# Softmax of the last two batches in turns, and the last pair's end in two halves

## The diff under test

Groups 12 to 15 now are batch 6 heads 0 to 3, batch 7 heads 0 to 3, batch 6 heads 4 to 7, batch 7 heads 4 to 7. The first half of the division of the last pair waits for two groups only and not for four. Norm, normalising (dl2), transposes (dlt), logits and routing (dll) of the last pair go in two halves of four tiles, and each expert tile waits for its own half. The planner's table of lengths is updated slightly, and its table of priorities is replaced. In the first stage one wait is added ahead of an2.

```diff
@@ -51,6 +51,17 @@
     return 2 if i == PAIRS - 1 else 1
 
 
+def group(n):
+
+    b, k = divmod(n, 2)
+    return (2 * PAIRS - 2 + k, b - (2 * PAIRS - 2)) if n >= 4 * (PAIRS - 1) else (b, k)
+
+
+def same_rows(n):
+
+    return n - 3 if n == 4 * (PAIRS - 1) + 1 else n - 4
+
+
 LENGTH = {
     ('PE', 'pc'): 1.84, ('DVE', 'pc'): 0.44, ('PE', 'pm'): 2.0, ('ACT', 'pm'): 1.01, ('DVE', 'pvw'): 2.25,
     ('POOL', 'pk'): 8.3, ('DVE', 'an1'): 2.4, ('POOL', 'an1'): 1.78, ('DVE', 'an2'): 2.12, ('POOL', 'anx'): 2.91,
@@ -61,29 +72,30 @@
...
 LATENCY = {
     ('SP', 'bxl', 'PE', 'bxt'): 4.5, ('SP', 'cst', 'PE', 's1'): 8.5,
 }
 HOP = 0.1
 URGENCY = {
-    'an2': -80, 'anx': 40, 'aot': 10, 'apk': 10, 'bcb': -40, 'bcm': -160, 'bga': -40, 'bgt': 20, 'blm': -20,
-    'bn1': -10, 'bn3': 20, 'bn4': -80, 'btr': -10, 'bw': -10, 'bxl': 20, 'byo': 10, 'ckp': 20, 'cn2': -10, 'cn3': -40,
-    'cn4': -80, 'cpt': -20, 'cpv': 10, 'cst': 80, 'cto': 20, 'dl': 40, 'dlg': -10, 'dn1': -20, 'dn2': -40, 'ds': -10,
-    'dst': -40, 'dtr': -40, 'dw': -80, 'ex': 40, 'fin': 20, 'mt': 40, 'mtc': 10, 'pk': 160, 'pm': -10,
+    'akx': 160, 'an2': 20, 'anm': 80, 'apk': -160, 'atr': -40, 'bcm': 160, 'bgb': 20, 'bn3': 80, 'bn4': -160,
+    'brk': -10, 'btr': -10, 'byo': 160, 'ckp': -20, 'cn1': -80, 'cn2': 160, 'cn3': 10, 'cn4': -40, 'cpt': 40,
+    'cst': -160, 'cto': 20, 'dl2': 10, 'dlg': 80, 'dn1': 20, 'dn2': -160, 'ds': -40, 'dw': -80, 'dy': 80, 'ex': 40,
+    'fil': 20, 'fin': 80, 'ldv': 20, 'mt': 10, 'pc': -80, 'pv': -10, 'pvo': 80, 'pvw': -40,
 }
-NEAR = 0.1
+NEAR = 0
 
 
 def plan():
@@ -225,29 +237,29 @@
             op(SP, "cto", b, 0, .6, of(POOL, "cpt", b), ring(b, SP, "cst", b - 1, lag=8.0))
             op(SP, "cst", b, 0, 4.0, of(SP, "cto", b, lag=4.5), ring(b > 1, PE, "s2", 4 * (2 * b - 3) + NC - 1, 3),
                ring(not b, SP, "ckp"))
-            for h in range(H1):
-                n, gr = H1 * b + h, 2 * b + h // 4
+        for gr in range(4 * p, 4 * p + 4):
+            b = group(gr)[0]
+            for n in range(4 * gr, 4 * gr + 4):
                 for k in range(2):
                     op(PE, "s1", n, k, .55, of(SP, "cst", b, lag=7.5), take="pair")
                     op(DVE, "mx", n, k, 1.24, of(PE, "s1", n, k), ring(gr > 1, DVE, "msp", gr - 2), give=("s1", n, k))
-                if h % 4 == 3:
-                    op(DVE, "msp", gr, 0, 2.2, of(DVE, "mx", n, 1), ring(gr > 1, PE, "mt", gr - 2))
-                    op(PE, "mt", gr, 0, .5, of(DVE, "msp", gr), take="pair")
-                    op(ACT, "mt", gr, 0, .5, of(PE, "mt", gr), ring(gr > 3, PE, "s2", 4 * (gr - 4) + NC - 1, 3),
-                       give=("mt", gr, 0))
-                    op(DVE, "mtc", gr, 0, .7, of(ACT, "mt", gr))
-                    for c in range(NC):
-                        u = NC * gr + c
-                        for x in range(4):
-                            op(PE, "s2", u, x, .26, of(DVE, "mtc", gr), take="one")
-                            op(ACT, "ex", u, x, .62, of(PE, "s2", u, x), ring(u > 1, PE, "pv", (u - 2) // NC, (u - 2) % NC),
-                               of(DVE, "apr", PAIRS - 1), give=("s2", u, x))
-                        op(PE, "pv", gr, c, 1.1, of(ACT, "ex", u, 3), of(DVE, "cpv", b),
-                           ring(c == 0 and gr, ACT, "pvo", gr - 1))
-                    op(ACT, "pvo", gr, 0, .65, of(PE, "pv", gr, NC - 1), ring(gr % 4 == 0 and gr, PE, "fin", p - 1, 1))
+            op(DVE, "msp", gr, 0, 2.2, of(DVE, "mx", n, 1), ring(gr > 1, PE, "mt", gr - 2))
+            op(PE, "mt", gr, 0, .5, of(DVE, "msp", gr), take="pair")
+            op(ACT, "mt", gr, 0, .5, of(PE, "mt", gr), ring(gr > 3, PE, "s2", 4 * same_rows(gr) + NC - 1, 3),
+               give=("mt", gr, 0))
+            op(DVE, "mtc", gr, 0, .7, of(ACT, "mt", gr))
+            for c in range(NC):
+                u = NC * gr + c
+                for x in range(4):
+                    op(PE, "s2", u, x, .26, of(DVE, "mtc", gr), take="one")
+                    op(ACT, "ex", u, x, .62, of(PE, "s2", u, x), ring(u > 1, PE, "pv", (u - 2) // NC, (u - 2) % NC),
+                       of(DVE, "apr", PAIRS - 1), give=("s2", u, x))
+                op(PE, "pv", gr, c, 1.1, of(ACT, "ex", u, 3), of(DVE, "cpv", b),
+                   ring(c == 0 and gr, ACT, "pvo", gr - 1))
+            op(ACT, "pvo", gr, 0, .65, of(PE, "pv", gr, NC - 1), ring(gr % 4 == 0 and gr, PE, "fin", p - 1, 1))
         fin = "fil" if p == PAIRS - 1 else "fin"
         for k in range(2):
-            op(PE, fin, p, k, 1.1, of(ACT, "pvo", 4 * p + 3), take="pair")
+            op(PE, fin, p, k, 1.1, of(ACT, "pvo", 4 * p + (1 + 2 * k if fin == "fil" else 3)), take="pair")
             op(DVE, fin, p, k, 1.35 if fin == "fin" else 2.6, of(PE, fin, p, k), ring(p, POOL, "fin", p - 1),
                of(DVE, "bcb", PAIRS - 1), give=(fin, p, k))
         if fin == "fin":
@@ -258,20 +270,28 @@
         i = p
         if i < PAIRS - 1:
             norm("dn1", i, of(POOL, "fin", i), ring(i, DVE, "dn2", i - 1))
+            op(DVE, "dn2", i, 0, 2.2, of(POOL, "dn1", i), ring(i, PE, "dtr", i - 1))
+            op(PE, "dtr", i, 0, 1.1, of(DVE, "dn2", i), take="pair")
+            op(ACT, "dtr", i, 0, 2.0, of(PE, "dtr", i), ring(i > 1, PE, "dx", i - 2, NT - 1), ring(i > 1, PE, "dlg", i - 2), give=("dtr", i, 0))
+            op(PE, "dlg", i, 0, 1.95, of(ACT, "dtr", i), take="pair")
+            op(DVE, "dlg", i, 0, 1.3, of(PE, "dlg", i), give=("dlg", i, 0))
         else:
-            own_norm("en1", 0, of(DVE, "fil", i, 1), of(DVE, "dn2", i - 1))
-        op(DVE, "dn2", i, 0, 2.2, of(POOL, "dn1", i) if i < PAIRS - 1 else of(POOL, "en1", lag=.1), ring(i, PE, "dtr", i - 1))
-        op(PE, "dtr", i, 0, 1.1, of(DVE, "dn2", i), take="pair")
-        op(ACT, "dtr", i, 0, 2.0, of(PE, "dtr", i), ring(i > 1, PE, "dx", i - 2, NT - 1), ring(i > 1, PE, "dlg", i - 2), give=("dtr", i, 0))
-        op(PE, "dlg", i, 0, 1.95, of(ACT, "dtr", i), take="pair")
-        op(DVE, "dlg", i, 0, 1.3, of(PE, "dlg", i), give=("dlg", i, 0))
+            for k in range(2):
+                op(DVE, "en1", 0, k, 1.6, of(DVE, "fil", i, k), of(DVE, "dn2", i - 1))
+                op(POOL, "en1", 0, k, 1.2, of(DVE, "en1", 0, k, lag=.1))
+                op(DVE, "dl2", i, k, 1.4, of(POOL, "en1", 0, k, lag=.1), of(PE, "dtr", i - 1))
+                op(PE, "dlt", i, k, .55, of(DVE, "dl2", i, k), take="one")
+                op(ACT, "dlt", i, k, 1.0, of(PE, "dlt", i, k), of(PE, "dx", i - 2, NT - 1), of(PE, "dlg", i - 2), give=("dlt", i, k))
+                op(PE, "dll", i, k, 1.0, of(ACT, "dlt", i, k), take="one")
+                op(DVE, "dll", i, k, .9, of(PE, "dll", i, k), give=("dll", i, k))
         for j in range(NT):
-            op(PE, "dx", i, j, 1.8, of(PE, "dlg", i), of(DVE, "dw"), take="pair")
+            logits, k = ("dll", j // 4) if i == PAIRS - 1 else ("dlg", 0)
+            op(PE, "dx", i, j, 1.8, of(PE, logits, i, k), of(DVE, "dw"), take="pair")
             if on_pool(i, j):
-                op(DVE, "dx", i, j, 1.24, of(PE, "dx", i, j), of(DVE, "dlg", i), summed_on_pool((i, j), 3), give=("dx", i, j))
+                op(DVE, "dx", i, j, 1.24, of(PE, "dx", i, j), of(DVE, logits, i, k), summed_on_pool((i, j), 3), give=("dx", i, j))
                 op(POOL, "dx", i, j, 2.3, of(DVE, "dx", i, j), ring(i, DVE, "ds", i - 1, halves(i - 1) - 1))
             else:
-                op(DVE, "dy", i, j, 2.0, of(PE, "dx", i, j), of(DVE, "dlg", i), ring(i, DVE, "ds", i - 1, halves(i - 1) - 1),
+                op(DVE, "dy", i, j, 2.0, of(PE, "dx", i, j), of(DVE, logits, i, k), ring(i, DVE, "ds", i - 1, halves(i - 1) - 1),
                    give=("dx", i, j))
         for k in range(halves(i)):
             z = NT * (k + 1) // halves(i) - 1
@@ -713,6 +733,10 @@
                     n = NORMS.index(kind)
                     s, m, d = st[:, n], mom[:, n], rstd[:, n]
                     p.wait_ge(stats_ready[kind], i + 1)
+                    if kind == "en1":
+                        p.wait_ge(stats_ready[kind], j + 1)
+                        tt(d[:, 4 * j:4 * j + 4], d[:, 4 * j:4 * j + 4], mhalf[:, 0:4], ALU.pow).then_inc(rstd_ready[kind], 1)
+                        continue
                     if kind in OWN_NORMS:
                         tt(d, d, mhalf[:, :], ALU.pow).then_inc(rstd_ready[kind], 1)
                         continue
...
@@ -899,10 +923,10 @@
                         nc.scalar.activation(terms[:, t, 0, :], ps[:, 512 * t:512 * t + 512], ACT.Identity,
                                              bias=bqk[:, t:t + 1]).then_inc(c_t1, 1)
                 if kind == "mt":
-                    b, h = i // 2, i % 2
+                    b, h = group(i)
                     a.wait_ge(c_mt, i + 1)
                     if i >= 4:
-                        a.wait_ge(c_s2x, 16 * (i - 3))
+                        a.wait_ge(c_s2x, 16 * (same_rows(i) + 1))
```

(85 more changed lines are left out.)

## What the kernel has to compute

```python
mod = (silu(L1_c) @ L1_wmod).reshape(8, 6, 1, -1)
sa, ca, ga, sb, cb, gb = (mod[:, k] for k in range(6))   # ga, gb kept off zero
h = layernorm(x) * (1 + ca) + sa
# attention, 8 heads of 16; v has 128 features per head, summed over heads in the reshape
xn = layernorm(h) * gamma + beta
q, k, v = heads(xn @ Wq + bq), heads(xn @ Wk + bk), heads(xn @ Wv + bv)
p = softmax(q @ k.T / sqrt(16))
att = p @ v
x = x + ga * att.reshape(S, B, D, H).sum(axis=-1).reshape(B, S, D)
# routing to one expert of eight, computed densely by the kernel
h = layernorm(x) * (1 + cb) + sb
chosen = argmax(h @ gate_w.T)
x = x + gb * (h + expert_w[chosen] @ h)
```

## Where the time went without the edit

| what | value |
|---|---|
| median of 3 runs | 710.96 us (709.32 to 713.96) |
| profiled execution, its own time | 712.1 us |
| span of the profile | 710.3 us |
| TensorE busy | 630.6 us, 89% |
| VectorE busy | 518.5 us, 73% |
| ScalarE busy | 376.7 us, 53% |
| GpSimd busy | 331.0 us, 47% |
| load of an operand stack, from issue to landing | 7.5 us, 56 of them |
| last softmax matmul (line 1494) starts | 641.0 us |

### Its profile

How to read it: one execution, slowest core, us unless ns; L and a number is a source line. 1 busy time by engine, 2 the same in 40 slices (tenths; PEclk the granted TensorE clock), 3 DMA queues, 4 the chain that set the end, 5 groups by cost and what they waited for, 6 DMA issues and landing times. The chain is left out here.

```text
span 710.3 us, 11766 instructions
## 1 busy us (share of the span) xinstructions
PE 630.6 (89%) x3791; PEld 390.8 (55%) x3791; DVE 518.5 (73%) x1283; ACT 376.7 (53%) x848; POOL 331.0 (47%) x374
## 2 busy tenths in 40 slices
PE   8987887999799889898888998999899999997884
PEld 4656557998799789776653722332322333444341
DVE  6586947465477965344788678999998897588977
ACT  2342047568846567554378775776577569041010
POOL 5122386065568577777103445443231110869534
PEclk9999999999999999999899999999999999999899
DMA  8200436588878889899951525351525500010111
GB/s 337 92 1 1 126 112 203 153 274 277 261 234 257 264 279 299 286 277 333 265 186 61 105 90 104 89 90 54 81 69 111 83 7 1 0 30 0 31 30 30
DMA packets 40316, 99.18 MB, mean 140 GB/s; under 512 B 6352, under 2 KB 17424, under 8 KB 38720
## 3 DMA queue, kind: packets, MB, share of 16 engines
q1 hardware_dynamic: 35728, 89.71, 43.6%
q0 software_dynamic: 4096, 8.40, 3.6%
q10 hardware_dynamic: 432, 0.34, 0.2%
HBM read 76.20 MB, written 22.02 MB: 138 GB/s over the span
## 5 line engine op out<-in xcount | busy, mean ns | idle before, releaser
L913 ACT ACTIVATE bufa<-PS 128x512 f32<-128x512 f32 x256 | 134.9, 604 | 71.7 <-PE PS L1484 40.0
L1211 DVE TENSOR_REDUCE mxs<-PS 128x2 f32<-128x1024 f32 x128 | 150.8, 1219 | 28.5 <-PE PS L1469 27.8
L872 ACT ACTIVATE bufb<-PS,bufb 128x128 f32<-128x128 f32 x368 | 103.6, 377 | 63.7 <-PE PS L1435 63.3
L1435 PE MATMUL PS<-bufb 128*128 128x128 f32 x736 | 100.1, 283 | 9.5 <-DMA bufb<-in_experts_dram 7.1
L1443 PE MATMUL PS<-bufb 128*128 128x128 f32 x736 | 99.9, 281 | 5.4 <-ACT bufb L872 5.3
L1435 PEld LDWEIGHTS PS<-bufb 128*128 128x128 f32 x736 | 92.1, 196 | 16.5 <-issue 11.4
L1443 PEld LDWEIGHTS PS<-bufb 128*128 128x128 f32 x736 | 91.4, 194 | 11.1 <-ACT bufb L872 7.6
L751 POOL DMA_INDIRECT slots_in<-bufb x64 | 65.4, 1022 | 64.0 <-DVE bufb L1157 45.5
L1484 PE MATMUL PS<-stk 108*128 108x512 bf16 x256 | 83.4, 383 | 7.6 <-ACT bufa L913 4.5
L1469 PE MATMUL PS<-stk 96*128 96x512 bf16 x256 | 76.7, 387 | 5.7 <-DVE mxs L1211 4.7
L762 POOL DMA_INDIRECT bufb<-slots_out,bufb x64 | 62.8, 981 | 34.3 <-issue 29.9
(11 more groups left out here) (251 smaller groups left out, 959.2 us busy)
## 6 DMA issues: line engine op xcount, KB each, us to landing
bufb<-in_experts_dram SPq DMA_DIRECT2D x92, 514.0 KB, 5.0
stk<-split SPq DMA_DIRECT2D x56, 128.0 KB, 7.5
slots_out<-bufb SPq DMA_DIRECT2D x24, 256.0 KB
split<-terms SPq DMA_DIRECT2D x8, 768.0 KB
bufb<-slots_in SPq DMA_DIRECT2D x20, 256.0 KB, 3.4
slots_in<-hb SPq DMA_DIRECT2D x2, 1536.0 KB, 9.6
stk<-split SPq DMA_DIRECT2D x8, 384.0 KB, 4.6
X<-in_x_dram SPq DMA_DIRECT2D x4, 512.0 KB, 7.1
```

Of the source, the lines that this page charges most:

```text
L872: last = nc.scalar.activation(hs[:, n % HR, fc, :], ps[:, P * fc:P * fc + P], ACT.Gelu_apprx_tanh, bias=ws[:, n % WR, F + fc:F + fc + 1])
L913: nc.scalar.activation(probs[:, i % PR, j, :], psum("s2", i, j), ACT.Exp, scale=DH1 ** -0.5)\
L1211: nc.vector.tensor_reduce(mxs[:, gr % 2, 2 * j:2 * j + 2, h], psum("s1", i, j).rearrange("p (c n) -> p c n", c=2), axis=AX.X, op=ALU.max)\
L1435: last = nc.tensor.matmul(ps[:, P * fc:P * fc + P], ws[:, n % WR, P * fc:P * fc + P], xq[:, q % 2, P * x:P * x + P], start=True, stop=True)
```

## On the chip

Slower: a run takes 1.9% more time than it did.

The changed kernel takes 726.98 us (median of 10 runs, 722.46 to 730.15), the kernel before 712.75 us (10 runs, 709.32 to 717.77). The ratio is 1.0192, with a 95% interval of 1.0157 to 1.0227: slower by about 14 us. The profiled execution has a span of 720.3 us against 710.3 us. It was among the fastest of its kernel (722.09 us, against a median of 726.98), so the two traces show 10 of the 14 us.

What follows compares the result with a forecast made beforehand. The prediction took the kernel, where the change acts, as held by VectorE first and TensorE second. 6 and 3 us back against 2 us more gave net -7 us, for 704 us, with 694 to 714 us to hold 8 times in 10.

Steps and rivals of the forecast that it cites:

- the new table of priorities: Reorders instructions of all stages; may move the first 600 us by several us either way, widening the range more than moving its centre.
- The hand-over at the end: Before the last pair's experts: transposes at 678.26, copy, logits until 683.22 us; second half's runs beside first half's expert tiles.
- held by VectorE first: Where the change acts, 600 to 705 us: VectorE busy 84.8 us of 105, TensorE, named second, 88.0.
- 6 us of VectorE's idle time behind 640 us: From 640 to 705 us VectorE idles 2.5, 2.0 and 4.3 us; 6 of these 8.8 us come back.
- 3 us from 600 to 640 us: VectorE idles 11.5 us in this stretch; 3 us come back, since ready half-tiles fill gaps.
- doubled small operations: Small operations of norm and routing, such as the 1.01 us sum of moments, are issued twice: 2 us more.
- net 7 us: Sum for the end: 6 and 3 us of VectorE idle time back, against 2 us more for operations issued twice.
- The named way to the other side: Scores wait for two demoted operand-stack loads, 7.5 us each: costs 15 us against 7 given back, about 719 us.

## Looking back

### Why the prediction was wrong

Softmax goes through 16 groups of four heads, 0 to 15, of which 12 to 15 are the last pair's. The prediction was 704 us, and the kernel took 726.98 us against 712.75 us before.

**The main cause, which the prediction gave no direction.** It treated the new table of priorities as something that moves the first 600 us "either way" and widens the range, and put it at nothing in the sum. In fact the order of instructions ahead of the last pair carries the whole loss of 14 us. With that order put back to the old one, and turns, halves and new priorities kept, the kernel took 712.99 us against 716.22 us before in the same comparison (ratio 0.9966, 0.9929 to 1.0004). With the old order up to group 8 only, and the changed kernel's own order from there to the end, it took 714.83 us against 714.59 us (ratio 0.9981, 0.9941 to 1.0021). With the old end and only the new order ahead, it took 727.25 us (ratio 1.0167), close to the 726.98 us of the whole change. This is shown, not argued.

**Where it is lost.** The new order up to the first scores costs nothing (715.27 us, ratio 1.0009). Extended through softmax groups 0 to 3, it costs 1.2% (724.51 us, ratio 1.0117), and through groups 4 to 7 as well 1.9% (725.7 us, ratio 1.0191). The first step is clear of noise; whether groups 4 to 7 add anything is not, as the intervals overlap. Between two kernels that differ in the order of groups 0 to 3, that stretch takes 82.9 us against 74.6 us. Over nine traces it takes 74.6 to 78.8 us with the old order and 80.4 to 83.4 us with the new, and the means differ by 5.0 us.

**The mechanism there stays open.** Three things are read from the traces, and no kernel isolates any of them. Pair 2's norm goes ahead of group 2's split of maxima, so three score reductions remain behind a solid run of expert tiles during which VectorE waits 5.5 us, and group 4 starts 8.7 us later (416.8 against 408.1 us). TensorE's 4.6 us of extra idle time in the stretch lies in good part elsewhere: 2.4 us of it before that run, where its longest waits are for ScalarE. And the same instructions take longer: from the new order up to the first scores to the new order up to group 8, TensorE's 3,793 matmuls go from 630.0 to 639.1 us, at a mean granted clock of 0.962 and 0.953, and VectorE's 1,283 instructions from 517.6 to 525.5 us.

**The reading of the diff as two independent parts failed too.** The prediction took the new end for a local change. But the planner ranks each operation by the longest path behind it, so a new end reorders what lies ahead even with the old priorities: TensorE's planned order then leaves the old one at its 180th operation of 803, still in the first block. The new structure with the old tables took 733.94 us (ratio 1.0286), more than the whole change. How much of that comes from the order ahead was not tested; in its trace the stretch from group 12 to the end is 8.7 us longer too (174.7 against 166.0 us). The tables alone took 726.14 us (ratio 1.0188).

**The hand-over at the end was read rightly, the gain was mis-sized.** It was said that the second half's transposes, copy and logits would run beside the first half's expert tiles, and they do: at 701.58 to 704.41 us in the trace after, while VectorE works on expert tiles. The prediction called this part held by VectorE first. That holds from 640 us on (VectorE busy for 56.3 us of 65, TensorE for 49.4), but from 600 to 640 us, where it also wanted time back, TensorE is the busier, 38.6 us against 28.5. It was also said that 6 us of VectorE's idle time behind 640 us and 3 us from 600 to 640 us would come back, against 2 us of doubled small operations, net 7 us. With the old order ahead the new end brought 3 us by the medians, and the interval includes no gain. In the trace of that kernel VectorE idles 30.8 us from group 12 to the end (161.60 less 130.85), against 32.2 us before (166.00 less 133.80), and TensorE 23.3 us against 24.0 us. The waits moved, and did not go: with batches in turns the last softmax matmuls run into the end, at 687.8 us and not 641.0 us in the trace of the change, and the last division and norm still follow behind them. What the doubled small operations cost was not isolated. The turns also bring a wait that the prediction's sum left out: batch 7's operand stack takes the place of batch 5's, whose last use is in group 11. Its load waits 25.5 us for that, is issued at 581.97 us, and group 13, now batch 7's, starts 41.1 us behind group 12 (600.7 against 559.6 us). Before, group 13 was still batch 6's and started 12.5 us behind (556.8 against 544.3 us).

**The named way to the other side missed its cause.** It was that scores would wait for demoted loads of the operand stacks, for about 719 us. The stack of batch 1 is indeed issued later, at 344.00 us in the trace after against 334.28 us before, and that of batch 7 at 581.97 against 558.96 us. But from group 0 to the end no wait of TensorE's score matmuls is put down to a load; those that the profile names are for VectorE's or ScalarE's work. With the late load of batch 7 in place (issued at 576.23 us), but the old order up to group 8, the kernel took 714.83 us and lost nothing. The direction it warned of came true by another road, and the time lay 8 us above it, outside the range.

**A tempting reading of the trace was refuted.** From group 8 to 12 the change takes 14.0 us longer than before. The same order from group 8 on, behind the old order up to group 8, gave 714.83 us in total (ratio 0.9981). Removing the most visible delay of the stretch, a chain of 12.5 us from the split of group 8's maxima to its last copy that went down to 2.7 us, left the kernel at 724.07 us (ratio 1.0167, 1.0108 to 1.0226), against 1.0192 for the change.

### What to carry to other kernels

When one planner orders the whole program by the path behind each operation, a change at the end is a change everywhere: freeze the order of the stages ahead, try the new end alone, and only then let the priorities move. Compare traces at cuts where the same work is done, since a longer stretch between two marks can be work moved; here the order of a stretch that was 14 us longer cost nothing measurable. Take each stretch from several traces: the one of groups 0 to 3 varied from 74.6 to 78.8 us with one and the same order. A long wait seen on one engine is a candidate and no more until a kernel without it has been timed.

### What the runs showed of the hardware

Small VectorE copies next to large GpSimd operations took several times as long here. Three copies of 12x512 bf16 took 0.70 us alone and 4.05 us in the trace after, where GpSimd ran two operations of 128x1024 from 510.31 us, by its timeline:

```profile
510.31 2.35 POOL L803 TENSOR_TENSOR wa<-wa,modb 128x1024 f32<-128x1024 f32 x1 [18.16 <-DVE wa L1277]
512.75 2.48 POOL L804 TENSOR_TENSOR X<-X,wa 128x1024 f32<-128x1024 f32 x1
```

When the copies were moved ahead of these operations they took 0.70 us again. The Trainium skill's page "SBUF — State Buffer", section "Who interferes with whom", says that a copy can use the port pair that VectorE shares with GpSimd, and that the later one is then blocked for the whole instruction of the other. By that rule, the trace agrees: the copies end at 515.4 us, within 0.2 us of the end of GpSimd's second operation (515.2 us). On the path or not is another matter. VectorE's busy total rose from 518.5 to 527.2 us after the change, and it was 524.8 us or more in every trace with the new order up to group 8, against 518.8 us or less in every one with the old order of groups 0 to 7. But only one collision was taken away, in group 8, and that gave back little; what all of them together cost was not timed.

Also, repeated executions of the kernel before spread from 709.24 to 721.06 us over all comparisons. Single profiles of kernels that differ by 1% can thus come out in the wrong order: the profiled execution with the new order up to group 8 took 732.64 us, and the median of that kernel is 725.7 us.
